# Taking block 0's rows of 13 small embedding tables with one-hot matmuls on TensorE instead of gathers by GpSimd

**Profiler page.** One profiled execution on the slowest core, in us unless ns is written; L12 is line 12 of the kernel. 1 busy time (PEld: TensorE's weight loads), 2 busy tenths in 40 slices (PEclk: granted clock), 3 DMA queues, 4 the chain that ended last, 5 costly groups with the idle time before them and its releaser, 6 DMA issues.

```text
span 964.0 us, 18073 instructions
## 1 busy us (share of the span) xinstructions
PE 909.9 (94%) x3610; PEld 662.6 (69%) x3610; DVE 768.9 (80%) x2358; ACT 640.5 (66%) x2191; POOL 757.0 (79%) x421
## 2 busy tenths in 40 slices
PE   0389999999999999999999999999999999999998
PEld 0167777677777777777677777777777767777674
DVE  4058888889888888898888888888878788888993
ACT  2047677667767776677677767776776767677573
POOL 7658888787888888898988888988876767676671
PEclk9799999999999999999999999999999999999999
DMA  5022221112222111122221111222111111111000
GB/s 190 12 60 55 55 56 44 30 38 52 54 54 54 46 41 40 40 54 54 54 54 43 41 40 41 54 54 54 52 47 32 38 39 52 52 52 52 1 1 0
DMA packets 33574, 45.29 MB, mean 47 GB/s; under 512 B 11057, under 2 KB 13873, under 8 KB 33426
## 3 DMA queue, kind: packets, MB, share of 16 engines
q1 hardware_dynamic: 29458, 42.97, 16.0%
q0 software_dynamic: 4096, 2.11, 1.6%
HBM read 6.43 MB, written 0.00 MB: 7 GB/s over the span
## 4 chain that ended last, share of the span: by engine, by line
PE 84%; DVE 8%; issue 4%; POOL 3%; DVEq 0%; DMA 0%; ACT 0%; POOLq 0%
PE bank L739 22%; PE bank L741 22%; PE bank L740 22%; PE acc L726 14%; DVE acc_v L577 4%; POOL rows L315 3%; DVE z L531 2%; PE bank L688 2%; PE bank L803 1%; DVE sum L259 1%; DVE sum_v L259 0%; DVE sums L642 0%; PE bank L798 0%; PE bank L703 0%; PE bank L782 0%
## 5 line engine op out<-in xcount | busy, mean ns | idle before, releaser
L343 POOL TENSOR_TENSOR acc_p<-acc_p,terms 128x1024 f32<-128x1024 f32 x223 | 549.4, 2463 | 148.2 <-ACT terms L461 144.7
L577 DVE SCALAR_TENSOR_TENSOR acc_v<-bank,scale,acc_v 128x128 f32<-128x128 f32 x1984 | 534.8, 340 | 133.5 <-PE bank L741 133.0
L461 ACT ACTIVATE terms<-bank,scale 128x128 f32<-128x128 f32 x1792 | 488.1, 383 | 205.1 <-PE bank L741 195.7
L739 PE MATMUL bank<-w_hi,cur_hi 128*128 128x512 f32 x1024 | 469.9, 459 | 2.9 <-DVE acc_v L577 2.8
L741 PE MATMUL bank<-w_hi,cur_lo 128*128 128x512 f32 x1024 | 405.8, 396 | 0.0
L740 PE MATMUL bank<-w_lo,cur_hi 128*128 128x512 f32 x1024 | 404.8, 395 | 0.0
L739 PEld LDWEIGHTS bank<-w_hi,cur_hi 128*128 128x128 f32 x1024 | 192.8, 188 | 86.2 <-DVE acc_v L577 38.6
L740 PEld LDWEIGHTS bank<-w_lo,cur_hi 128*128 128x128 f32 x1024 | 193.5, 189 | 75.9 <-issue 37.1
L741 PEld LDWEIGHTS bank<-w_hi,cur_lo 128*128 128x128 f32 x1024 | 192.9, 188 | 46.7
L726 PE MATMUL acc<-z,w 128*128 128x512 f32 x320 | 166.0, 602 | 10.7 <-DVE z L531 6.7
L531 DVE TENSOR_TENSOR z<-rolled,x_rep 128x512 f32<-128x512 f32 (+1 forms) x155 | 137.4, 887 | 3.1 <-DMA rolled<-x_rep 1.2
(11 more groups left out here) (60 smaller groups left out, 213.1 us busy)
## 6 DMA issues: line engine op xcount, KB each, us to landing
rolled<-x_rep SPq DMA_DIRECT2D x496, 64.0 KB, 2.0
rolled<-x_rep SPq DMA_DIRECT2D x31, 192.0 KB
w<-in_w SPq DMA_DIRECT2D x1, 2048.0 KB, 8.5
rows<-in_tbl,ids_sb POOLq DMA_INDIRECT x64, 2.5
w_top_sb<-in_w_top SPq DMA_DIRECT2D x2, 512.0 KB, 8.9
next_rows<-in_tbl,next_ids POOLq DMA_INDIRECT x64, 2.6
w<-in_w_forth SPq DMA_DIRECT2D x1, 320.0 KB, 3.3
w_back<-in_w_back SPq DMA_DIRECT2D x1, 320.0 KB, 3.6
```

What stands on the lines that cost most here:

```text
L343: nc.gpsimd.tensor_tensor(acc4_p[:, par], acc4_p[:, par], terms[:, place], ALU.add).then_inc(s_added_p, 1)
L461: last = nc.scalar.activation(dest[:, c, hh], bank[:, N2 * hh:N2 * (hh + 1)], ACT.Copy, scale=scale[:, par, h, d:d + 1])
L577: nc.vector.scalar_tensor_tensor(out=total, in0=src, scalar=x_h, in1=total, op0=ALU.mult, op1=ALU.add).then_inc(s_added_v, 1)
L739: nc.tensor.matmul(bank[:], hi, w2_hi[:, g], start=True, stop=False)
```

**Old kernel.**

- median of 3 runs: 966.96 us (966.08 to 968.65)
- the profiled execution's time, span: 965.86 us, 964.0 us
- PE busy: 909.9 us (94%)
- VectorE, ScalarE, GpSimd busy: 768.9, 640.5, 757.0 us
- indirect DMAs of blocks 0 and 1 (L315, rows): 64, 1.011 us each
- warming matmuls (L711): 16 instructions, 8.9 us busy
- granted TensorE clock, mean: 0.993

**Task.**

```python
def reference(dense_ctx, ids, tbl_0..tbl_31, W_top1, b_top1, W_top2, b_top2, W_top3, filter_0, filter_1):
    # B = 512 samples, F = 32 fields, D = 32 coordinates; tbl_f has 1,000, 1,250, 12,500 or 125,000 rows
    e = stack([tbl_f[ids[:, f]] for f in range(32)], axis=1)        # (512, 32, 32)
    x0 = prev = e
    outs = []
    for W in (filter_0, filter_1):                                  # (1, 32*32, 128), (1, 32*128, 128)
        z = einsum('bhd,bmd->bhmd', x0, prev).reshape(b, h * m, d)
        cur = relu(einsum('bpd,pn->bnd', z, W[0]))
        prev = cur
        outs.append(cur)
    z = sum(concatenate(outs, axis=1), axis=-1)                     # (512, 256)
    h = concatenate([z, dense_ctx], axis=1)                         # (512, 272)
    h = maximum(h @ W_top1 + b_top1, 0.0)                           # (512, 512)
    h = maximum(h @ W_top2 + b_top2, 0.0)                           # (512, 256)
    return h @ W_top3                                               # (512, 1)
```

**Patch.** The 13 tables of 1,000 or 1,250 rows are put first in the order of the fields. For block 0 their rows come no longer by gathers: the ids of the 13 fields are broadcast to all partitions, ScalarE turns them into float32, VectorE compares them with the row numbers into blocks of 128 table rows x 128 samples (8 or 10 blocks a table, 118 in all), and TensorE multiplies each block with 128 rows of the table, which are now loaded to SBUF, and adds up in PSUM. ScalarE copies the result into block 0's rows. GpSimd gathers the other 19 fields of block 0, then 16 fields of block 1 instead of 11 ahead of the first tile. There are 4 warming matmuls instead of 8, and they stand behind the one-hot matmuls. The hidden layers at the end use w2's memory instead of their own.

```diff
--- before.py
+++ after.py
@@ -55,11 +55,12 @@
 PER_STEP = HG * ED
 UNITS = G * PER_STEP
 J = 5
-EARLY = 11
+EARLY = 16
 LATE_TILES = 5
 GATHER_TILES = 8
-WARM = 8
-NEARLY = 5
+WARM = 4
+SMALL_ROWS = 10 * P
+CHUNKS = 3
 K1T = 3
 
 
@@ -103,7 +104,14 @@
     return not isinstance(n, int) or n > 0
 
 
+def k_tiles(table):
+
+    return -(-table.shape[0] // P)
+
+
 def tower(nc, a, tables, out):
+    small = [k_tiles(table) for table in tables if table.shape[0] <= SMALL_ROWS]
+    most = max(small)
     with ExitStack() as ctx:
         def sb(name, shape, dt=F32):
             return ctx.enter_context(nc.sbuf_tensor(name, shape, dt))
@@ -125,6 +133,10 @@
         w2 = sb("w2", [P, G, COLS])
         w2_hi = sb("w2_hi", [P, G, COLS], F32R)
         w2_lo = sb("w2_lo", [P, G, COLS], F32R)
+        small_ids = sb("small_ids", [P, len(small), P], I32)
+        small_ids_f = sb("small_ids_f", [P, len(small), P])
+        small_rows = sb("small_rows", [P, sum(small), D])
+        row_of = sb("row_of_sb", [P, most])
         dense = sb("dense_sb", [3 * F, B])
         dense_f = sb("dense_f", [3 * F, B], F32R)
         w_dense = sb("w_dense", [3 * F, H1])
@@ -154,9 +166,8 @@
 
         done2 = sb("done2", [P, BLOCKS - 1, N2])
         sums = sb("sums", [P, 2, B])
-        hid1 = sb("hid1", [P, H1 // P, B])
-        hid2 = sb("hid2", [P, H2 // P, B])
-        y_row = sb("y_row", [1, B])
+        hid1, hid2 = w2[:, 0:H1 // P], w2[:, H1 // P:(H1 + H2) // P]
+        y_row = w2[0:1, (H1 + H2) // P]
 
 
         banks = [ps(f"bank{i}") for i in range(max(ROUNDS))]
@@ -190,8 +201,13 @@
         s_staged = sem("s_staged")
         s_x_t = sem("s_x_t")
         s_x_rep = sem("s_x_rep")
-        s_nearly = sem("s_nearly")
         s_moved = sem("s_moved")
+        s_small_ids = sem("s_small_ids")
+        s_small_ids_f = sem("s_small_ids_f")
+        s_small_rows = [sem(f"s_small_rows{c}") for c in range(CHUNKS)]
+        s_one_hot = sem("s_one_hot")
+        s_taken = sem("s_taken")
+        s_small_in = sem("s_small_in")
         s_first = [sem(f"s_first{j}") for j in range(J)]
         s_rolled = [sem(f"s_rolled{j}") for j in range(J)]
         s_scale = sem("s_scale")
@@ -222,6 +238,15 @@
         s_y_row = sem("s_y_row")
 
         LAST = NT // 2 - 1
+        first_row = [sum(small[:n]) for n in range(len(small) + 1)]
+        cuts = [len(small) * c // CHUNKS for c in range(CHUNKS + 1)]
+        one_hot = rolled[:].rearrange("p j c -> p (j c)")
+        bank_small = banks_rolled[0]
+
+        def one_hot_of(n):
+
+            start = n % 2 * (J * COLS // 2)
+            return one_hot[:, start:start + small[n] * P].rearrange("v (k b) -> v k b", b=P)
 
         def over_pairs(eng, pair_of_tiles):
 
@@ -264,6 +289,14 @@
         @block.sync
         def _(sp):
             sp.dma_start(ids[:], a["ids"]).then_inc(s_ids, 16)
+            sp.dma_start(small_ids[:].rearrange("p n b -> p (n b)"),
+                         a["small_ids"].to_broadcast([P, len(small) * P])).then_inc(
+                             s_small_ids, 16)
+            sp.dma_start(row_of[:], a["row_of"]).then_inc(s_small_ids, 16)
+            for c in range(CHUNKS):
+                some = slice(first_row[cuts[c]], first_row[cuts[c + 1]])
+                sp.dma_start(small_rows[:, some], a["small_rows"][:, some]).then_inc(
+                    s_small_rows[c], 16)
             sp.dma_start(ident[:], a["ident"]).then_inc(s_ident, 16)
             sp.dma_start(w1[:].rearrange("p j n -> p (j n)"), a["w1_forth"]).then_inc(s_w1_in, 16)
             sp.dma_start(w1_back[:].rearrange("p j n -> p (j n)"), a["w1_back"]).then_inc(
@@ -330,7 +363,7 @@
                 pool.wait_ge(s_rows, t)
 
             def move_rows(t):
-                pool.wait_ge(s_gather, 16 * F * (t + 1))
+                pool.wait_ge(s_gather, 16 * (F * (t + 1) - len(small)))
                 nc.gpsimd.tensor_copy(rows[:, bass.ds(t, 1)].rearrange("p o f d -> p (o f) d"),
                                       next_rows[:]).then_inc(s_rows, 1)
 
@@ -370,10 +403,8 @@
 
             pool.wait_ge(s_ids, 16)
 
-            gather(rows[:, 0], ids[:, 0], range(F - NEARLY))
-            pool.sem_inc(s_nearly, 1)
-            gather(rows[:, 0], ids[:, 0], range(F - NEARLY, F))
-            pool.wait_ge(s_gather, 16 * F)
+            gather(rows[:, 0], ids[:, 0], range(len(small), F))
+            pool.wait_ge(s_gather, 16 * (F - len(small)))
             pool.sem_inc(s_rows, 1)
             gather(rows[:, 1], ids[:, 1], range(EARLY))
             tile_work(-1, 0)
@@ -381,7 +412,7 @@
             late = spots(range(EARLY, F), LATE_TILES * G)
             for k in range(PER_BLOCK - 2):
                 tile_work(k // 2, k % 2, late[k * G:(k + 1) * G], 1)
-            pool.wait_ge(s_gather, 16 * F * 2)
+            pool.wait_ge(s_gather, 16 * (F * 2 - len(small)))
             pool.sem_inc(s_rows, 1)
 
 
@@ -401,6 +432,8 @@
         @block.scalar
         def _(act):
 
+            act.wait_ge(s_small_ids, 32)
+            nc.scalar.activation(small_ids_f[:], small_ids[:], ACT.Copy).then_inc(s_small_ids_f, 1)
             act.wait_ge(s_w2_in, 16)
             for g in range(0, G, 2):
                 nc.scalar.activation(w2_hi[:, g:g + 2], w2[:, g:g + 2], ACT.Copy).then_inc(
@@ -409,8 +442,17 @@
             nc.scalar.activation(dense_f[:], dense[:], ACT.Copy).then_inc(s_dense_hi, 1)
             nc.scalar.activation(w_dense_f[:], w_dense[:], ACT.Copy).then_inc(s_dense_hi, 1)
 
+            def take_small():
+
+                act.wait_ge(s_taken, len(small))
+                nc.scalar.activation(
+                    rows[:, 0, 0:len(small)].rearrange("p f d -> p (f d)"),
+                    bank_small[:, 0:len(small) * D], ACT.Copy).then_inc(s_small_in, 1)
+
             def stage(tile, pair, p):
 
+                if not due(tile):
+                    act.wait_ge(s_small_in, 1)
                 act.wait_ge(s_rows, pair // PAIRS + 1)
                 if due(tile - 1):
                     act.wait_ge(s_x_t, tile)
@@ -476,6 +518,7 @@
                         if live(2 * pair + p) and s % WAYS == 1:
                             make_terms(2 * pair + p, p, s)
 
+            take_small()
             over_pairs(act, pair_of_tiles)
 
 
@@ -502,6 +545,20 @@
             nc.vector.memset(z1[3 * F:, J - 1], 0.0).then_inc(s_zeroed, 1)
             dve.wait_ge(s_w1_in, 32)
             nc.vector.tensor_tensor(w1[:], w1[:], w1_back[:], ALU.add).then_inc(s_w1, 1)
+            dve.wait_ge(s_small_ids, 32)
+            dve.wait_ge(s_small_ids_f, 1)
+            for n, k in enumerate(small):
+                if due(n - 1):
+                    dve.wait_ge(s_taken, n - 1)
+                dest = one_hot_of(n)
+                of_b, of_row = small_ids_f[:, n], row_of[:, 0:k]
+                nc.vector.tensor_tensor(
+                    dest,
+                    bass.AP(tensor=of_b.tensor, offset=of_b.offset,
+                            ap=[list(of_b.ap[0]), [0, k], [1, P]]),
+                    bass.AP(tensor=of_row.tensor, offset=of_row.offset,
+                            ap=[list(of_row.ap[0]), [1, k], [0, P]]),
+                    ALU.is_equal).then_inc(s_one_hot, 1)
             for n, g in enumerate(range(0, G, 2)):
                 dve.wait_ge(s_w2_hi, n + 1)
                 nc.vector.tensor_tensor(w2_lo[:, g:g + 2], w2[:, g:g + 2],
@@ -654,6 +711,15 @@
 
         @block.tensor
         def _(pe):
+            for n, k in enumerate(small):
+                if n in cuts:
+                    pe.wait_ge(s_small_rows[cuts.index(n)], 16)
+                pe.wait_ge(s_one_hot, n + 1)
+                for i in range(k):
+                    last = nc.tensor.matmul(bank_small[:, D * n:D * (n + 1)], one_hot_of(n)[:, i],
+                                            small_rows[:, first_row[n] + i], start=i == 0,
+                                            stop=i == k - 1)
+                last.then_inc(s_taken, 1)
             pe.wait_ge(s_ident, 16)
             pe.wait_ge(s_w1, 1)
             pe.wait_ge(s_w2_lo, G // 2)
@@ -706,7 +772,6 @@
 
             def first_layer1():
 
-                pe.wait_ge(s_nearly, 1)
                 for _ in range(WARM):
                     nc.tensor.matmul(acc1[:], ident[:], w2[:, 0], start=True, stop=True)
                 transposes(-2, 0)
@@ -811,7 +876,7 @@
             last.then_inc(s_y, 1)
 
 
-def layer1_rows():
+def layer1_rows(order):
 
 
     import numpy as np
@@ -823,9 +888,9 @@
             if j == J - 1 and p >= F // 2:
                 continue
             m = (i + k) % F
-            forth[p, j] = i * F + m
+            forth[p, j] = order[i] * F + order[m]
             if k:
-                back[p, j] = m * F + i
+                back[p, j] = order[m] * F + order[i]
     return forth, back
 
 
@@ -844,14 +909,28 @@
     f0 = np.asarray(inputs["L0_rec_filter_0"])[0]
     f1 = np.asarray(inputs["L0_rec_filter_1"])[0]
```

(22 more changed lines are left out.)

**Estimate beforehand.** TensorE's first transposes were taken to set the end: starting 3 to 7 us earlier, plus 1.5 us from the full clock, gives 4.5 to 8.5, likeliest 6.5 us. Predicted 960.5 us, 8 times in 10 within 953 to 967.

**Outcome.** Change in run time: +2.2%.

The kernel became slower: 987.83 us median of 4 runs (987.01 to 989.64) against 966.99 us (966.08 to 968.65). The ratio is 1.0216, 95% interval 1.0196 to 1.0236, so 20.8 us more. The forecast was 960.5 us, within 953 to 967, with 0.15 for slower.

A forecast was written before the change was run, and what follows sets the result against it.

The forecast's parts named there:

- a first tile staged earlier: Head: first tile staged near 30 us, first transposes at about 40 to 44 instead of 46.80, 3 to 7 us earlier.
- The removed gathers: GpSimd in the head: thirteen gathers fewer at 1.24 us each save 16 us; the 19th is issued near 27.
- The first transposes do set the end: TensorE is busy nearly without a gap from the first staged tile on, so what moves that tile moves the end.
- gain by running at the full clock: Head, TensorE: the first transposes and the 20 behind them run at the full clock, worth 1.5 us.
- The strongest way to slower: One-hot matmuls never raise the clock: 236 x 0.18 = 42 us, TensorE done at 55, time about 980 us.
- all ways to slower together: The chance given to a kernel slower by over 0.3%: 0.15.
- 0.18 us a pair at half clock: TensorE, one-hot stretch: pace of a weight load plus matmul at half clock; 3.6 us for some first 20 pairs.
- 0.09 to 0.11 us a pair after the first 20: TensorE, one-hot stretch: the other 216 pairs at this estimated pace, so done at 36 to 40 us.
- Two smaller terms: Head: VectorE's sum moves from 5.83 to about 11 and one-hot matmuls start at 13; four warming matmuls add 3.5 us.
- 42 us (middle of the forecast): Head, TensorE: start of the first transposes, forecast at about 40 to 44 us.
- the forecast 29: VectorE in the head: one-hot compares take 17 us, until about 29, and the split of w2 follows until 34.

**Why the prediction was wrong.**

The forecast was a gain of 6.5 us, from a first tile staged earlier. The measured kernel is 20.8 us slower. The main cause is TensorE's clock in the new one-hot matmuls: 236 pairs of a 128-column weight load and a 32-column matmul ran at 0.214 us each, 50.5 us in all, since they never raised the clock from its lower level, 1.2 GHz. Until they are done nothing of the first tile can be staged, and everything behind it moved.

**What was right.** The removed gathers went as said: the last of 19 was issued at 28.17 us (27 was forecast), where the last of 32 had been issued at 43.15. The first transposes do set the end: they start 24.75 us later and the span is 21.2 us longer. That these and the 20 transposes behind them gain by running at the full clock was right, at 1.8 us for 1.5. The strongest way to slower that the forecast named is what happened: short matmuls that never raise the clock, with TensorE done at 55 us and a time of 980 us; all ways to slower together had a chance of 0.15. It was too mild because it took 0.18 us a pair at half clock. That was the mean of 16 transposes of the kernel before (2.85 us), during which the granted clock rose from 0.50 to 1.00, so it mixed both levels. At the measured 0.214 us the pairs took 50.5 us and not 42, and TensorE was done with them at 66.5.

**The step that failed: 0.09 to 0.11 us a pair after the first 20.** It was taken from matmuls of 128 columns at the end of the kernel, six in 0.66 us, where the granted clock had been 1.00 for hundreds of microseconds. As the time of a pair at the upper clock it was right: with 512-column matmuls put between the fields the same pairs came every 0.106 us. Wrong was that this stream, after its first 20 pairs, would reach that pace, as the 512-column warming matmuls did in the kernel before. In 50.5 us it did not. Three changes to the kernel show that the clock was the cause. With seven 512-column matmuls ahead, 20 pairs were counted in 2 us until about 22 us and 11 in 2 us after it, where the granted clock falls from 1.00 to 0.50, with TensorE busy all the time. With each one-hot matmul made four times as wide, and nothing else changed, the stretch shrank from 50.5 to 28.65 us and the kernel took 967.8 us, level with the 967.2 us of the kernel before. With seven 512-column matmuls ahead and one more after each table's pairs, the kernel took 975.3 us. Each time TensorE did more work in less time.

The Trainium skill, TensorE: Matmul & The Clock Gate, section What's actually happening, says that activity releases the throttle. For this stream the traces differ: it kept TensorE and its weight loads busy for 50 us and stayed at the lower pace, so the measurement decides: here it mattered what the activity was.

**Two smaller terms, also missed.** The one-hot matmuls began at 16.01 us and not at 13: VectorE's compares stand behind the sum of the weights, which the new transfers put off from 5.83 to 13.91 us (11 was forecast). And the warming matmuls took 5.2 us and not 3.5, because the first of the eight instructions still came every 0.85 us. Together these terms give the start of the first transposes: 42 us (middle of the forecast), 3 from the later start, 25 from the pairs (50.5 us instead of about 25) and 1.7 from the warming matmuls are 71.7 us; measured were 71.55.

**What the clock does not explain.** With the matmuls four times as wide the clock was up for all but the first 20 pairs or so, yet the kernel was no faster than before. TensorE took its last pair at 44.5 us, then waited 2.13 us for the split of w2, which stands behind the last compare on VectorE. The compares wait in turn for TensorE to free one of two one-hot buffers, so the split started at 41.8 us and not at the forecast 29. At about 47.2 us, 0.6 us after that wait, the granted clock fell from 1.00 to 0.50, and the warming matmuls took 5.2 us again. So the gain was not to be had with all 13 tables in this order of work. An order with the split ahead of the compares was not tested.

**Fewer tables do bring a gain.** With only the six tables of 1,000 rows on TensorE (96 pairs, 20.7 us at the same 0.215 us) the matmuls end 10 us before the 26th gather lands, and the kernel took 958.33 us, 0.991 of the kernel before (0.9894 to 0.9927). That is 8.9 us, and 8.0 between the profiled spans. Of these only 2.4 are seen in the head, as the gathers slowed down and the first transposes, behind a wait of TensorE, ran at the lower clock; 5.5 come in the main loop, and why they do is not settled.

**What to carry to other kernels.**

A matmul stream's time per instruction must be taken from a stretch with the same clock and the same shape, and whether a new stream raises the clock is to be tested and not taken for granted: here 128-column weight loads with 32-column matmuls stayed at half pace for 50 us. When two engines share a job, find out by measured rates which of them ends last; here TensorE did with 13 tables and GpSimd, by 10 us, with six, which turned +20.8 us into -8.9. Sizes between six and 13 were not tried. Before trusting a granted clock of 1.00, divide a stretch by its count of instructions and compare with a stretch of the same instructions whose pace is known.

**What the runs showed of the hardware that I had not expected.**

- A pair of a 128-column float32 weight load and a matmul instruction of 32 columns took 0.106 us at the upper clock and 0.214 at the lower. With 128 columns it took 0.11 (six in 0.67 us) and 0.21 (some 20 in the first 4.2 us): the further columns cost next to nothing.
- The 32-column stream neither raised the clock nor held it: started at the upper clock at 16 us, it lost it at about 22 us without a gap in TensorE's work.
- The granted clock read 1.00 from the start of every trace up to the first fall in it, also where the pace was half: 11 pairs counted in 2 us under 1.00 in the changed kernel, the same 11 under 0.50 behind the fall in the kernel with matmuls ahead.
- A gather's issue on GpSimd took 1.86 to 1.97 us instead of 0.94 where it lay beside VectorE's compares and subtractions, both with two inputs in SBUF. The Trainium skill, GPSIMD Engine Reference, section 1. Specifications, says that the two engines share their SBUF interfaces and contend where VectorE has two SBUF inputs; this case's traces agree. With 26 gathers in the head the last one was issued at 40.67 us, and the 26th of the kernel before at 35.65.
